# Splitting the scores and the average of a head on TensorE, and moving VectorE's head addition between the two maxima

## The edit

From head 12 on, PE runs the first half of the scores of head i, the output product of head i-4, the high-part matmuls of the average of head i-3, the second half of the scores of head i, and then the low-part matmuls of that average. On DVE the addition of head i-4 stands between the two maxima, and the copy of the average out of PSUM (`sum_out`) comes right after the combined maximum, ahead of `between(i)`. The exponentials of the null key are taken for two heads at once instead of four, in all heads. In a TURNS head, the wait for `turned` stands, as before, ahead of the average, and so now ahead of the second half of the scores.

```diff
--- before.py
+++ after.py
@@ -482,8 +482,8 @@
 
             def null_exps(g):
 
-                act.wait_ge(S("null_arg"), 4 * g + 4)
-                A.activation(pnull[:, 4 * g:4 * g + 4], pnull[:, 4 * g:4 * g + 4], ACT.Exp).then_inc(S("pnull"), 1)
+                act.wait_ge(S("null_arg"), 2 * g + 2)
+                A.activation(pnull[:, 2 * g:2 * g + 2], pnull[:, 2 * g:2 * g + 2], ACT.Exp).then_inc(S("pnull"), 1)
 
             def norm_tiles(b, t0, t1):
 
@@ -554,8 +554,8 @@
 
             for i in range(NHEADS):
                 exps(i)
-                if i % 4 == 3:
-                    null_exps(i // 4)
+                if i % 2:
+                    null_exps(i // 2)
                 if i == 1:
                     query_hi(4, 5, 2)
                     value_output(0, PAIR6)
@@ -786,13 +786,12 @@
                 V.scalar_tensor_tensor(out=lo[:, part], in0=raw_of(k)[:, part], scalar=WSCALE, in1=hi[:, part],
                                        op0=ALU.mult, op1=ALU.subtract).then_inc(S("w_lo"), 1)
 
-            def head_max(i):
-                for half in range(2):
-                    unit = 2 * i + half
-                    dve.wait_ge(S("s_mm"), unit + 1)
-                    V.tensor_reduce(mx[:, i % 2, half:half + 1], region(unit), op=ALU.max, axis=AX_X,
-                                    negate=True).then_inc(S("dve_step"), 1)
-                    n[0] += 1
+            def half_max(i, half):
+                unit = 2 * i + half
+                dve.wait_ge(S("s_mm"), unit + 1)
+                step(V.tensor_reduce(mx[:, i % 2, half:half + 1], region(unit), op=ALU.max, axis=AX_X, negate=True))
+
+            def whole_max(i):
                 settle()
                 V.tensor_scalar(negm[:, i:i + 1], mx[:, i % 2, 0:1], mx[:, i % 2, 1:2], nneg[:, i:i + 1],
                                 op0=ALU.min, op1=ALU.min).then_inc(S("m_ready"), 1)
@@ -812,7 +811,7 @@
             def add_head(h):
 
                 b, zh = h // H, ps[:, o_bank(h), P:2 * P + 1]
-                dve.wait_ge(S("pnull"), h // 4 + 1)
+                dve.wait_ge(S("pnull"), h // 2 + 1)
                 dve.wait_ge(S("zh_mm"), h + 1)
                 step(V.tensor_scalar(den[:, h:h + 1], zh[:, P:P + 1], pnull[:, h:h + 1], None, op0=ALU.add))
                 settle()
@@ -989,8 +988,14 @@
                     projected(0, spare_bank(i))
                 elif i == 53:
                     values_out(0, ps[:, spare_bank(i), 0:2 * P])
-                head_max(i)
-                if i >= 4:
+                half_max(i, 0)
+                if i >= 12:
+                    add_head(i - 4)
+                half_max(i, 1)
+                whole_max(i)
+                if i >= 12:
+                    sum_out(i - 3)
+                elif i >= 4:
                     add_head(i - 4)
                 null_arg(i)
                 if i == 0:
@@ -1011,7 +1016,7 @@
                 elif i == 3:
                     query_both(7, 4)
                 between(i)
-                if i >= 3:
+                if 3 <= i < 12:
                     sum_out(i - 3)
             add_head(60)
             sum_out(61)
@@ -1188,7 +1193,7 @@
                                        c_of(b, part)[:, t0 + t, :], ident16[:, :])
                 last.then_inc(S("turn_mm"), 1)
 
-            def scores(i):
+            def scores(i, halves=(0, 1)):
 
                 b = i // H
                 pe.wait_ge(S("ql_ready"), i + 1 if i < H else H)
@@ -1199,7 +1204,7 @@
                     pe.wait_ge(S("turned"), 4 * b)
                 q = slice(i * P, (i + 1) * P)
                 hT, lT = (c_of(b, 2 + k).rearrange("p t d -> p (t d)") for k in range(2))
-                for half in range(2):
+                for half in halves:
                     unit = 2 * i + half
                     if unit == 1:
                         pe.wait_ge(S("c0_lo"), 2)
@@ -1220,7 +1225,7 @@
                                       start=kk == 0, stop=kk == 2)
                     last.then_inc(S("s_mm"), 1)
 
-            def average(h):
+            def average_high(h):
 
                 b, s = h // H, h % 3
                 out_ = ps[:, o_bank(h), 0:P]
@@ -1232,10 +1237,18 @@
                 for t in range(JT):
                     mm(out_, c_of(b, 0)[:, t, :], pT[:, s, 0, t, :], start=t == 0, stop=False)
                     mm(out_, c_of(b, 1)[:, t, :], pT[:, s, 0, t, :], start=False, stop=False)
+
+            def average_low(h):
+                b, s = h // H, h % 3
+                out_ = ps[:, o_bank(h), 0:P]
                 pe.wait_ge(S(f"plT{h % 2}"), 16 * (h // 2 + 1))
                 for t in range(JT):
                     last = mm(out_, c_of(b, 0)[:, t, :], pT[:, s, 1, t, :], start=False, stop=t == JT - 1)
                 last.then_inc(S("o_mm"), 1)
+
+            def average(h):
+                average_high(h)
+                average_low(h)
 
             def to_output(h):
                 pe.wait_ge(S("o_out"), h + 1)
@@ -1277,7 +1290,7 @@
                         project(0, spare_bank(i))
                     else:
                         project_values(0, ps[:, spare_bank(i), 0:2 * P])
-                scores(i)
+                scores(i, (0, 1) if i < 12 else (0,))
                 if i >= 4:
                     to_output(i - 4)
                 if i == 0:
@@ -1312,7 +1325,10 @@
                         pe.wait_ge(S("qkv_ready"), 1)
                     elif i == 53:
                         pe.wait_ge(S("val_ready"), 1)
-                    average(i - 3)
+                    average_high(i - 3)
+                    if i >= 12:
+                        scores(i, (1,))
+                    average_low(i - 3)
             for h in range(NHEADS - 3, NHEADS):
                 to_output(h - 1)
                 average(h)
```

## The computation

```python
sim = jnp.einsum('bhid,bhjd->bhij', q * scale, k)
attn = jax.nn.softmax(sim, axis=-1)
out = jnp.einsum('bhij,bhjd->bhid', attn, v)
out = out.transpose(0, 2, 1, 3).reshape(b, n, h * d)
out = out @ Wo
return _ln(out, lno_s, lno_b)
```

## Baseline

| | |
|---|---|
| median of 3 runs | 492.72 us (491.3 to 492.73) |
| the profiled execution's own time | 488.71 us |
| its span | 487.0 us |
| PE busy | 433.3 us (89%) |
| DVE busy | 385.3 us (79%) |
| ACT busy | 330.6 us (68%) |
| POOL busy | 311.0 us (64%) |
| mean granted TensorE clock | 0.951 |
| transposing DMA queue, share of 16 engines | 87.2% |

### Its profile

The page is one execution under the profiler, slowest core; times in us unless marked ns, Lnnn a source line. Parts: engine busy times, 40 slices in busy tenths (PEclk is TensorE's granted clock), DMA queues, the critical chain, the costliest instruction groups (busy, mean ns, idle before and its releaser), DMA issues.

```text
span 487.0 us, 11739 instructions
## 1 busy us (share of the span) xinstructions
PE 433.3 (89%) x4717; PEld 320.8 (66%) x4717; DVE 385.3 (79%) x868; ACT 330.6 (68%) x407; POOL 311.0 (64%) x183
## 2 busy tenths in 40 slices
PE   3788599999999989999998999999999999747664
PEld 3654357777777767777766777777777776634444
DVE  3986668798988879999877699999889897456464
ACT  2476636888688688887875898877677887433323
POOL 1315428866667896977768966868669997724100
PEclk9999979999999999999999899999999999985767
DMA  8908558899999979999999899999999999920000
GB/s 268 339 1 168 113 110 142 178 200 173 159 182 189 192 139 181 212 197 203 203 199 199 163 206 207 182 195 217 178 197 203 201 185 191 198 50 1 1 0 24
DMA packets 276590, 79.71 MB, mean 164 GB/s; under 512 B 267399, under 2 KB 274360, under 8 KB 276152
## 3 DMA queue, kind: packets, MB, share of 16 engines
q1 hardware_dynamic: 274536, 76.61, 87.2%
q10 hardware_dynamic: 2000, 2.36, 1.5%
HBM read 11.58 MB, written 0.26 MB: 24 GB/s over the span
## 4 chain that ended last, share of the span: by engine, by line
PE 51%; DVE 15%; DMA 12%; POOL 8%; ACT 7%; issue 5%; SPq 1%; POOLq 0%; DVEq 0%; ACTq 0%
PE ps L1099 49%; DMA ring<-pl 8%; POOL pl L337 5%; DVE mx L793 4%; ACT pw L474 3%; DMA mask<-in_mask 2%; ACT ph L481 2%; DMA ring<-ph 1%; POOL ln_col L345 1%; PE ps L1187 1%; DVE cs L763 1%; ACT ring L553 1%; DVE cs L779 1%; DMA cx<-in_w 1%; PE ps L1134 1%
## 5 line engine op out<-in xcount | busy, mean ns | idle before, releaser
L337 POOL TENSOR_TENSOR pl<-pw,ph 128x1024 f16<-128x1024 f32 x128 | 274.1, 2163 | 104.8 <-ACT ph L481 71.2
L1099 PE MATMUL ps<-ring,cs 128*128 128x128 f16 (+1 forms) x3200 | 191.2, 226 | 8.1 <-DMA ring<-pl 4.1
L1099 PEld LDWEIGHTS ps<-ring,cs 128*128 128x128 f16 (+1 forms) x3200 | 181.5, 100 | 12.9 <-DMA ring<-pl 5.0
L474 ACT ACTIVATE pw<-ps,negm 128x1024 f32<-128x1024 f32 x128 | 135.4, 1109 | 77.0 <-DVE negm L797 77.0
L793 DVE TENSOR_REDUCE mx<-ps 128x1 f32<-128x1024 f32 x128 | 154.3, 1220 | 30.3 <-PE ps L1099 28.0
L1099 PE MATMUL ps<-cs,qh 128*128 128x512 f16 x512 | 144.6, 384 | 6.2 <-ACT pw L474 4.5
L481 ACT ACTIVATE ph<-pw 128x1024 f16<-128x1024 f32 x128 | 128.0, 1053 | 7.3 <-DMA ring<-ph 7.3
L1099 PEld LDWEIGHTS ps<-cs,qh 128*128 128x128 f16 x512 | 48.0, 99 | 59.0 <-issue 9.2
L1099 PE MATMUL ps<-cs,ql 128*128 128x512 f16 x256 | 77.2, 384 | 0.0
L1099 PEld LDWEIGHTS ps<-cs,ql 128*128 128x128 f16 x256 | 25.4, 99 | 31.2 <-issue 1.7
L1099 PEld LDWEIGHTS ps<-wvo,osb 128*128 128x128 f32 x128 | 24.3, 192 | 11.1 <-DVE osb L810 2.4
(11 more groups left out here) (196 smaller groups left out, 342.1 us busy)
## 6 DMA issues: line engine op xcount, KB each, us to landing
cx<-in_ctx SPq DMA_DIRECT2D x3, 1024.0 KB, 15.6
cx<-in_w SPq DMA_DIRECT2D x8, 256.0 KB, 3.2
cs<-in_w SPq DMA_DIRECT2D x8, 256.0 KB, 3.5
ring<-ph SPq DMA_TRANSPOSE x64, 4.9
ring<-pl SPq DMA_TRANSPOSE x64, 4.8
cs<-in_Wq ACTq DMA_DIRECT2D x1, 512.0 KB, 7.0
cs<-in_Wkv SPq DMA_DIRECT2D x1, 512.0 KB, 6.8
cx<-in_ctx ACTq DMA_DIRECT2D x1, 512.0 KB, 8.3
```

What stands on the lines that cost most here:

```text
L337: G.tensor_tensor(pl[:, i % 2, keys], pw[:, unit % 4, :], ph[:, i % 2, keys], ALU.subtract).then_inc(S("pl_ready"), 1)
L474: A.activation(pw[:, unit % 4, :], region(unit), ACT.Exp, bias=negm[:, i:i + 1]).then_inc(S("p32_ready"), 1)
L1099: return T.matmul(o, a, b_, start=start, stop=stop, **k)
```

## Expected

PE was taken to bound the kernel where the change acts. The terms summed to 492.7 - 4 + 10 + 1 = 499.7 us, rounded down to 499 us for slack DVE may find, range 490.5 to 504.

## Measured

The kernel now needs 3.0% more time.

The change made the kernel slower: 504.51 us median (503.2 to 509.53, 4 runs) against 492.01 us (490.16 to 492.73) for the kernel before (4 runs), a ratio of 1.0298 with a 95% interval of 1.0237 to 1.0359. Some executions of a kernel are slower at a lower granted clock, and the ratios leave them out; of the runs told here these are three of the ten with VectorE's part alone. The profiled execution of the changed kernel took 503.2 us, its span is 501.5 us, 14.5 us more than before.

A forecast was written before the change was run, and what follows sets the result against it.

The forecast's parts named there:

- PE bounds these heads at 5.5 us: Where the change acts, PE takes 5.5 us a head with no gap, and the change removes no PE work.
- the added wait: In TURNS heads, the second half of the scores waits for DVE's copy of the transposed tiles: some 10 us.
- 0.9 us for the transposes: In TURNS heads, PE's transposes take 0.9 us of the 7.9 us after which PE wants the tiles.
- the context subtraction: DVE's side work of 1.54 us in most heads before a TURNS head, done before the tile copy; otherwise a column copy.
- The gain of 4 us: PE's two waits for exponentials that free a score region, 3.8 us, go as late POOL is better hidden: 4 us.
- The pipeline's drain: The last head's second half of the scores comes 2 us later, and the drain with it: 1 us added.

The follow-up runs named there:

- VectorE's part alone: The changed kernel with PE's old order in all heads, keeping only DVE's part, against the kernel before: 493.2 us median, ratio 1.003.

## Afterwards

### Why the prediction was right in direction and too low

The forecast was slower, 499.0 us with a range up to 504.0; the kernel took 504.51 us, against 492.01 us for the kernel before. The main cause of the measured outcome is the one that was forecast: in heads whose average waits for DVE to copy something out of a spare PSUM bank, the second half of the scores, which does not need the copy, was put behind that wait. In the profile PE waits 14.8 us for these copies, where it waited for none of them before, and the stretch of the heads (from head 4 to the self-attention) grew by 14.0 us, from 371.9 to 385.9 us. With DVE's side work moved behind the copies and nothing else changed, those waits were gone and the stretch was 11.1 us shorter; with both halves of the scores ahead of the wait in just these heads, 12.0 us shorter; with the split in just these heads it was 3.6 us longer than with the full change.

- PE bounds these heads at 5.5 us, and the split adds no work to it: right. An ordinary head took 5.49 us after, and PE's busy time in the stretch was 361.1 us before and 361.7 us after.
- The step that failed is the size of the added wait. It was forecast as some 10 us, all of it in the twelve heads in which context tiles are transposed, and came to 16.4 us. In these heads it was 11.8 us in ten waits. Heads 50 and 52 have the same wait, for the token copy and the projection, and cost 3.0 us more; the forecast left them out. In three heads the transposes themselves waited 0.5 us each, 1.6 us in all, for ACT's cast of the context, which the later maxima had pushed back; this wait was left out too.
- That the 11.8 us in the twelve heads came near the forecast's 10 is in part luck, as single heads were off in both directions. It had a wait of 0.9 us in ten heads and 1 to 2 us more in heads 31 and 43; by its own figures that is 10 to 13 us, of which it took the low end. It took 0.9 us for the transposes, which are 8 a head and take 0.44 us, so PE asks for the copy 0.5 us sooner than it said. And it took 1.54 us for the context subtraction, its mean, where in the changed kernel it takes 0.68 to 2.28 us, depending on POOL. So heads 12 and 15 had no wait, head 13 only 0.29 us and head 25 0.33 us, but head 29 had 1.19 us, head 27 1.62 us and head 43 1.90 us.
- The gain of 4 us, PE's waits for the exponentials that free a score region, came to 2.4 us (3.8 to 1.4). The reason holds, that the exponentials have more time against a late POOL, but the two long waits shrank to 0.9 and 0.5 us instead of going.
- The pipeline's drain was to cost 1 us and cost nothing. From the first scores of the last head to the end of the last output product there were 20.7 us before (410.73 to 431.46) and 20.8 us after (424.32 to 445.11).
- DVE's new order was not priced. By itself it made a ratio of 1.003 (0.9991 to 1.0069).

With the terms as measured, and 0.7 us less of waits for the transposed weights and the copy of the average, the forecast's sum would have been 492.7 + 16.4 - 2.4 - 0.7 = 506.0 us; from the 492.01 us of the paired runs it is 505.3 us. With the copies' waits removed in either way, the stretch is still 2.0 to 2.9 us longer than before the change. In the kernel with the side work behind the copies it is 2.9 us: PE is busy 1.0 us longer with the same matmuls (362.1 against 361.1 us) and idles 1.9 us more. The idle time is in short waits: 1.5 us more for the copy of the average, 1.4 us more for the transposed high parts and 1.6 us for ACT's cast, against 2.4 us less for the exponentials and 0.3 us less for the transposed low parts. DVE's order alone makes 2.4 us. Which part of the change is behind each of these waits stays open; no run separates them.

### What to carry to other kernels

When work on an engine that runs its instructions in program order is cut in two so that another engine can start earlier, look at every wait that stands between the parts: it now also holds work that does not need it, and it is asked for earlier by the length of what was moved. Here the waits in all ordinary heads had slack and were harmless, and twelve waits in special heads decided the outcome; go through all heads that have an extra step, not only the best known kind. The cheap remedy was on the other engine, to put the copy that is waited for ahead of side work that nobody waits for.

### What the runs showed of the hardware

The same DVE instruction took 0.68 us or over 2 us, by whether POOL was at work. It is the subtraction by which DVE makes the low parts of the context, with both inputs in SBUF; POOL's are the subtractions of the weights. Lines of the changed kernel's timeline (start us, duration us, engine, line, operation, operands, count, idle before):

```profile
189.89 4.67 POOL L337 TENSOR_TENSOR pl<-pw,ph 128x1024 f16<-128x1024 f32 x2 [1.49 <-DMA ring<-pl]
...
191.32 1.24 DVE L763 TENSOR_TENSOR cs<-cx,cs 128x508 f16<-128x508 f32 x1
...
214.51 4.22 POOL L337 TENSOR_TENSOR pl<-pw,ph 128x1024 f16<-128x1024 f32 x2 [3.51 <-ACT ph L481]
...
217.00 2.28 DVE L763 TENSOR_TENSOR cs<-cx,cs 128x508 f16<-128x508 f32 x1
...
220.00 4.22 POOL L337 TENSOR_TENSOR pl<-pw,ph 128x1024 f16<-128x1024 f32 x2 [1.27 <-ACT ph L481]
...
225.00 0.68 DVE L763 TENSOR_TENSOR cs<-cx,cs 128x508 f16<-128x508 f32 x1
```

At 225.00 POOL had ended, at 224.22. At 217.00 POOL was in the second of its two subtractions, which ended at 218.73; DVE ended at 219.28, 0.55 us after it. It took 2.28 us, about as long as waiting for POOL to end and then running alone. At 191.32 POOL was in the first of its two, which ended at 192.02; DVE ended at 192.56, again 0.54 us after it and in the middle of POOL's pair, and POOL's second took 2.58 us, where the first took 2.13. In these rows each side waits for the one instruction of the other that is under way, not for a whole run of them. The Trainium skill, "SBUF — State Buffer", section "Who interferes with whom", says that a DVE instruction with two inputs in SBUF contends with a GpSimd instruction that reads SBUF, that the lock is exclusive, and that the order of issue decides who is blocked. The trace agrees, with 2.28 us against 0.68 us. The copy of the tiles out of PSUM took 0.68 to 0.69 us in all twelve heads; one of them, at 192.49, fell within POOL's pair.

The start of the program varies with the granted clock. In the kernel that computes both halves of the scores first in the heads with a copy, 32 matmuls near the start took 6.21 us, in the kernel before 3.47 us. The windows that begin with them, first of the former, then of the kernel before (start and end in us, length, busy time and instructions of PE, PEld, DVE, ACT and POOL, granted clock, DMA share, GB/s):

```profile
14.58:22.00 7.42, 7.42 (x34) 6.68 (x35) 6.55 (x29) 2.90 (x10) 3.01 (x3) 0.52 1.01 409
```

```profile
14.89:22.00 7.11, 6.02 (x50) 5.01 (x51) 6.24 (x29) 3.87 (x12) 2.48 (x3) 1.00 1.00 410
```

A granted clock of 0.52 is close to the lower of the two levels, 1.2 GHz, and 1.00 is 2.4 GHz; PE had been busy for 5.5 us of the 14.6 to 14.9 us ahead of both windows, at a granted clock of 1.00 in both kernels. The change touches nothing that runs in these windows. The slow matmuls are 2.7 us of the 3.4 us by which the stretch of the heads began later, at 64.50 us instead of 61.11, which is why medians of a few runs say less here than the windows of the stretch that was changed.
